# Cross attention: where the mask and the expert biases stand in the load queue

## What was changed

The mask and bias loads, which stood at the end of the queue's work for the batch's second quad (q = 1), now stand in the third's (q = 2), between its queries and keys and its V.

```diff
                     if not (first and q < 2):
                         sp.wait_ge(sc_done, b * UNITS + (q - 1) * QU)
                         load_cross(sp, scratch, held, b, q)
-                    if not (first and q < 2):
-                        sp.wait_ge(pv_done, b * NQUAD + q - 1)
-                        load_cross_v(sp, scratch, held, b, q)
-                    if q == 1:
+                    if q == 2:
                         if not last:
                             if not first:
                                 sp.wait_ge(fill_done, b * TT)
                             sp.dma_start(mask[:], batch_mask(w, b + 1)).then_inc(mask_in, 16)
                         load_biases(sp, b)
+                    if not (first and q < 2):
+                        sp.wait_ge(pv_done, b * NQUAD + q - 1)
+                        load_cross_v(sp, scratch, held, b, q)
```

## The program it belongs to

```python
Q, K, V = heads(query, Wq, bq), heads(key, Wk, bk), heads(value, Wv, bv)   # 16 heads of 16
scores = jnp.einsum('bhqd,bhkd->bhqk', Q, K) / jnp.sqrt(jnp.float32(D))
scores = scores + adj[None, None, :, :]
scores = jnp.where(mask == 0, jnp.float32(-jnp.inf), scores)
weights = jax.nn.softmax(scores, axis=-1)
out = jnp.einsum('bhqk,bhkd->bhqd', weights, V)
...
h1 = jnp.einsum('td,efd->etf', xt, w1) + b1[:, None, :]
h3 = jnp.einsum('td,efd->etf', xt, w3) + b3[:, None, :]
y = jnp.einsum('etf,edf->etd', a, w2) + b2[:, None, :]
```

## Where the time went without the edit

| what | value |
|---|---|
| time, median of 3 | 1881.49 us (1880.4 to 1886.11) |
| profiled execution: time, span | 1886.85 us, 1885.3 us |
| cross-attention stage, 695 to 1220 us: ScalarE busy | 501.47 of 525.00 us |
| the same stage: VectorE busy | 470.98 us |
| the same stage: TensorE busy | 505.97 us |
| the same stage: granted TensorE clock, DMA share | 0.99, 0.36 |
| score matmuls (L702), waiting for the DMA of keys | 11.0 us in 6 waits |

### One profiled run, no edit

The page is one execution under the profiler, slowest core; times in us unless marked ns, Lnnn a source line. Parts: engine busy times, 40 slices in busy tenths (PEclk is TensorE's granted clock), DMA queues, the critical chain, the costliest instruction groups (busy, mean ns, idle before and its releaser), DMA issues. The chain is left out here.

```text
span 1885.3 us, 39159 instructions
## 1 busy us (share of the span) xinstructions
PE 1683.7 (89%) x10116; PEld 1020.2 (54%) x10117; DVE 1343.9 (71%) x3881; ACT 1033.2 (55%) x2063; POOL 591.7 (31%) x702
## 2 busy tenths in 40 slices
PE   4875899999969979999999999958689999999998
PEld 2543455555546655555565566547545455555554
DVE  3665777777627769899899999834455488888884
ACT  1233576676735569899999999924332122222221
POOL 2011122222225411133123213045357255555541
PEclk9997799999989989999999999988789999999999
DMA  3999456555357672334433332257622233333334
GB/s 120 251 273 254 93 104 113 101 103 111 59 164 241 223 214 65 85 67 102 103 90 80 93 95 65 62 178 249 200 78 86 85 51 56 56 56 56 56 50 123
DMA packets 357199, 221.83 MB, mean 118 GB/s; under 512 B 219189, under 2 KB 332734, under 8 KB 357054
## 3 DMA queue, kind: packets, MB, share of 16 engines
q1 hardware_dynamic: 327302, 152.78, 32.1%
q0 software_dynamic: 28032, 66.61, 15.3%
q10 hardware_dynamic: 1792, 1.57, 0.3%
HBM read 142.82 MB, written 80.81 MB: 119 GB/s over the span
## 5 line engine op out<-in xcount | busy, mean ns | idle before, releaser
L747 DVE CUSTOM_DVE_ANT_0 xa_neg<-xa_sc,kx_bias 128x512 f32<-128x512 f32 x512 | 337.1, 687 | 54.2 <-PE xa_sc L702 46.4
L794 ACT ACTIVATE xa_prob<-xa_neg,xa_nmax 128x512 f32<-128x512 f32 x512 | 352.6, 723 | 23.1 <-DVE xa_nmax L747 19.7
L712 PE MATMUL xa_ptp<-k_ident,xa_prob 128*128 128x128 f32 x2048 | 314.3, 276 | 3.0 <-ACT xa_prob L794 1.9
L712 PEld LDWEIGHTS xa_ptp<-k_ident,xa_prob 128*128 128x128 f32 x2048 | 251.4, 142 | 65.8 <-issue 20.6
L1067 DVE CUSTOM_DVE_ANT_0 sa_neg<-sa_sc,kf_causal 128x128 f32<-128x128 f32 (+3 forms) x512 | 231.8, 488 | 73.9 <-PE sa_sc L989 66.0
L2012 PE MATMUL ff_hp<-xk_w,ff_xgT 128*128 x576 | 259.1, 592 | 0.0
L1102 ACT ACTIVATE sa_pT<-sa_ring 128x512 f32<-128x512 f32 (+3 forms) x512 | 201.2, 444 | 101.8 <-PE sa_ring L1028 93.1
L702 PE MATMUL xa_sc<-hx_ks,hx_qs 96*128 96x512 bf16 x512 | 198.8, 389 | 18.5 <-DMA hx_ks<-scratch_parts 11.0
L780 ACT COPY xa_pT<-xa_ptp 128x512 f32<-128x512 f32 x320 | 183.6, 574 | 0.0
L989 PE MATMUL sa_sc<-hs_ks,hs_qs 96*128 96x128 bf16 (+3 forms) x512 | 154.7, 314 | 9.4 <-PEq L80 7.5
L2012 PEld LDWEIGHTS ff_hp<-xk_w,ff_xgT 128*128 128x128 f32 x576 | 103.8, 190 | 103.3 <-issue 103.3
(11 more groups left out here) (242 smaller groups left out, 2921.3 us busy)
## 6 DMA issues: line engine op xcount, KB each, us to landing
scratch_qkv<-ps_qkv SPq DMA_DIRECT2D x32, 384.0 KB, 3.4
scratch_parts<-ps_parts POOLq DMA_DIRECT2D x28, 384.0 KB, 4.0
scratch_parts<-pc_parts POOLq DMA_DIRECT2D x28, 384.0 KB, 2.7
ps_src<-scratch_qkv SPq DMA_DIRECT2D x64, 128.0 KB, 4.3
kx_mask<-in_mask_Bx1xSxS_ik_dram SPq DMA_DIRECT2D x8, 1024.0 KB, 5.6
rt_raw<-in_L_ffn_w_dram SPq DMA_DIRECT2D x16, 512.0 KB, 5.6
hx_qs<-scratch_parts SPq DMA_DIRECT2D x32, 192.0 KB, 2.9
hx_qs<-scratch_parts SPq DMA_DIRECT2D x96, 64.0 KB, 2.7
```

Source lines behind the costliest of these rows:

```text
L712: last = nc.tensor.transpose(ptp[:, i % NPT, kt * P:(kt + 1) * P], prob[:, i % NP_, kt * P:(kt + 1) * P], k["ident"][:])
L747: nc.vector.tensor_tensor_reduce(out=neg[:, j % NA], in0=sc[:, bank_of(j)], in1=bias[:, t], scale=-1.0, scalar=HUGE, op0=ALU.add, op1=ALU. ...
L794: nc.scalar.activation(prob[:, j % NP_], neg[:, j % NA], ACT.Exp, bias=nmax[:, j % NM:j % NM + 1], scale=-1.0).then_inc(prob_done, 1)
```

## A guess before measuring

ScalarE was taken to bound the stage, busy 501 of 525 us. Taking its six longest waits, 9.2 us, from 1881.5 us gave 1872.3 us, rounded up for a rest to 1873 us, range 1868.5 to 1878.5.

## Measured

Change in run time: -0.46%.

| | kernel before | kernel after |
|---|---|---|
| median of 20 runs | 1883.07 us (1879.29 to 1887.82) | 1874.18 us (1868.34 to 1881.10) |
| ratio, 95% interval | | 0.9954, 0.9944 to 0.9964 |
| profiled execution: time, span | 1886.85 us, 1885.3 us | 1870.95 us, 1869.4 us |
| first to last score matmul (L702) | 695.6 to 1219.4 us: 523.8 us | 696.2 to 1208.6 us: 512.4 us |
| TensorE waits for the DMA of keys | 11.0 us in 6 | none |

The change makes the kernel 8.9 us faster by the medians; the ratio of 0.9954 is a gain of 0.46%. The program of every engine but SyncE is the same; SyncE issues the same transfers in another order.

What follows compares the result with a forecast made beforehand.

Steps and rivals of the forecast that it cites:

- ScalarE bounds the stage, so its idle time is the gain: Whole stage: ScalarE is busy 501 of 525 us, so the change is worth what it takes out of ScalarE's idle time.
- The sum: Forecast time from the six longest ScalarE waits: 1881.5 - 9.2 = 1872.3 us, rounded up a little to 1873 us.
- All six waits go, 9.2 us together: Third quad, loop's six batches: longest ScalarE waits of 3.5, 1.0, 2.2, 1.2, 0.8 and 0.5 us should all go.
- Queries and keys go out 2.4 us sooner and no longer share the rings with mask and biases: SyncE's queue, third quad: earlier issue by 2.4 us, and rings no longer shared with 1 MB of mask and 640 KB of biases.
- A rest stays in the batch with the longest wait: Batch with the 3.5 us ScalarE wait, 1.1 us more than the earlier issue alone: sum rounded up a little for a rest.
- The mask and biases can wait: Mask comes about 6 us later, but GpSimd reads it after the third quad has begun; biases are read far later.
- The way to a slower kernel: the wait moves to the fourth quad: Mask and biases still in the rings at the fourth quad's loads: about 3.5 us in six batches, 1893 us; slower 0.03.

## Review

### Why the prediction was right, and where it missed

The forecast was 1873 us (1868.5 to 1878.5) from 1881.5 us, with 84% for faster. Measured were 1874.18 us against 1883.07 us, 20 runs each, a ratio of 0.9954 (0.9944 to 0.9964).

**The main cause.** In each of the loop's six batches the third quad's queries and keys had stood in SyncE's queue behind the loads of 1 MB of mask and 640 KB of biases. That put them late in two ways: they were issued about 2.4 us later, and in the second batch they landed 4.7 to 7.8 us after issue instead of 2.7 to 4.4 us. TensorE waited for them for 11.0 us in all. With mask and biases behind them the six waits are gone, and the time is 8.9 us shorter. Three kernels show that it is this and nothing else of the third quad:

- Eight loads of 256 bytes in the old place hold the queue up as long as mask and biases did. There was no wait, and the kernel took 1873.85 us against 1882.05 us. So the issue time alone is not enough.
- With mask and biases right in front of the fourth quad's queries and keys, six waits for keys, of 9.8 us, came back there, and the time was 1884.43 us against 1881.27 us. So it is the place behind these loads that matters, and not the quad.
- With 512 KB more ahead of the third quad the waits for keys grew to 17.2 us and the time to 1901.33 us against 1882.05 us.

**ScalarE bounds the stage, so its idle time is the gain.** The sum came out, but that ScalarE and not TensorE sets the pace was not shown. ScalarE is busy 501.31 us before and 501.59 us after, and its waits for the row maxima fell from 19.7 to 8.4 us, about what the stage lost (523.8 to 512.4 us). TensorE's busy time, with modelled ends, is as high (504.35 us of the 513.0 us after), and its own waits of 11.0 us give the stage's loss as well.

**All six waits go, 9.2 us together.** Right in the mechanism, and 9.2 against 8.9 us by the medians. That this is so close is in part luck. The one profile of each kernel shows 11.4 us in the stage, 2.2 us more than the sum, since the sum counted only the longest ScalarE wait of each batch. Left out were the short waits beside them (10.2 us with those) and what follows a long wait further on: in the kernel before, the granted clock was 0.80 and 0.82 over the 8 us after the two longest waits of TensorE (3.69 and 2.32 us) and 1.00 after the four of 0.90 to 1.57 us. How much of the 2.2 us this makes was not measured. The profiled execution of before, at 1886.85 us, is 3.8 us above that kernel's median and that of after, at 1870.95 us, 3.2 us below, so the pair of profiles overstates the gain: of their 15.9 us, 5.1 us lie behind the stage, where nothing was changed. Why the medians show less than the stage's 11.4 us stays open.

**Queries and keys go out 2.4 us sooner and no longer share the rings with mask and biases.** Right: the queries were issued 2.6 us after V's issues had ended and then 0.25 us after (second batch). The second effect had no size in the prediction. Over the six batches the last keys landed 12.4 us after the end of V's issues before and 6.8 us after the change, 5.5 us sooner, so more than half of it is not the 2.4 us of the queries' earlier issue.

**A rest stays in the batch with the longest wait.** Wrong, and the term was small. It was argued from 3.5 us against 2.4 us of earlier issue, which leaves out how much sooner the transfers land. In that batch the last keys came 14.2 us after V's issues before and 8.1 us after the change, 6.1 us sooner, and the wait had been 3.7 us. No wait was left.

**The mask and biases can wait.** Right, with less room than before. The mask's reader, GpSimd's fill, began 17.9 us after the mask had landed in the second batch of the kernel before (786.02 and 803.87 us) and 8.7 us after in the kernel after (790.96 and 799.67 us). The mask is issued 4.8 us later there, and its own transfer takes longer, 7.3 us in the median against 5.6 us. One step further down the queue GpSimd did wait for it, 15.2 us in 7 waits.

**The way to a slower kernel: the wait moves to the fourth quad.** It did not, since mask and biases were issued from 784 us and the fourth quad's queries and keys only at 796 us. That the fear was sound is shown by the run that put them 11 us further down (issued at 795 us), directly ahead of those loads: it gave the whole gain back.

**What the pieces are worth.** With only the biases moved behind, the kernel took 1872.86 us and with only the mask moved behind 1872.89 us, both against 1881.27 us (ratios 0.9957 and 0.9955): each gives the whole gain. The traces say why. TensorE comes to the third quad 10.6 to 10.8 us after the end of V's issues, in each of the six batches of each of these kernels, and whatever lands before that costs nothing. When the last keys landed, counted from the same moment (mean of the six batches, one profile each):

| ahead of the third quad's queries and keys | last keys landed |
|---|---|
| nothing (kernel after) | 6.8 us |
| four loads of 256 bytes | 8.0 us |
| eight loads of 256 bytes | 9.2 us |
| biases, 640 KB | 9.3 us |
| mask, 1 MB | 10.4 us |
| mask and biases (kernel before) | 12.4 us |
| mask, biases and 512 KB more | 13.4 us |

So there were 3.8 us to spare, and mask and biases together took 5.5 us. Issue time as long as theirs takes 2.4 us of that by itself. It is not the cause alone, but it is nearly half of the delay. Two things were not tried: the 1.6 MB in a single issue, and the same bytes sent from another engine's queue. So it stays open whether the bytes matter because they stand in the same queue or because they are in flight at all.

**The queue's order.** The Trainium skill, "DMA: Bandwidth & Descriptors", section "Two DMAs through the same engine are not ordered", says that within one queue of a DMA engine descriptors start in order but are pipelined. The landing times here fit that, without showing the order itself: the small transfers behind mask and biases take 4.7 to 7.8 us and ahead of them 2.7 to 4.4 us.

### What to carry to other kernels

A small load with a deadline goes ahead of a big one without, in the same queue; where to put the big one is read from the first moment at which somebody needs what comes behind it, and a place 6 us ahead of the next such load did no harm here, while a place directly ahead of it cost about 9 us. Here the sum came out from the idle time of an engine that is busy nearly all of the stage, taken at exactly the waits that go away. Count first how much time a load has to spare: issue time and bytes ahead of it both eat into it, and a load that is late by a little may need only a part of them taken away.

### What the runs showed of the hardware

A short stall of TensorE can cost more than its length, because the granted clock can fall behind it. The stage took 512.4 us without such waits, 523.8 us with 11.0 us of them in the kernel before, 522.1 us with 10.9 us of them ahead of the fourth quad, and 537.3 us with 17.2 us of them when 512 KB more stood ahead. The clock fell after two, one and five of the six waits for keys. In the kernel before, the stretch before and after the stall of 3.69 us that ends at 793.53 us (columns as in the other windows: window, length, busy us of TensorE, weight loads, VectorE, ScalarE, GpSimd, granted clock, DMA share, GB/s):

```profile
787.00:793.50 6.50, 2.85 (x22) 1.44 (x20) 3.39 (x10) 4.50 (x8) 0.00 (x0) 0.98 0.59 118
793.50:800.00 6.50, 6.47 (x38) 4.66 (x39) 4.03 (x12) 4.19 (x7) 0.00 (x0) 0.76 0.05 5
```

The same two stretches of the kernel after, without a stall:

```profile
787.00:793.50 6.50, 6.50 (x51) 3.83 (x49) 5.99 (x19) 6.44 (x12) 0.00 (x0) 1.00 0.65 229
793.50:800.00 6.50, 6.29 (x48) 4.04 (x45) 6.13 (x19) 6.27 (x13) 1.08 (x2) 1.00 0.53 108
```

The first score matmuls after the stall take 0.61 and 0.63 us, against 0.38 us at full clock, so TensorE ran at the lower of its two levels, 1.2 instead of 2.4 GHz, and became the engine that the others waited for: ScalarE did 4.19 us of work in 6.5 us. The same followed five of the six stalls of 2.59 to 3.17 us with more bytes ahead, and one of the six of 1.30 to 2.27 us with mask and biases ahead of the fourth quad. So with a stall of 3.00 us no fall is seen once, and with one of 2.27 us one is: the length of the stall alone does not decide it. The Trainium skill, "TensorE: Matmul & The Clock Gate", section "Part 1: The HAM clock gate", has the clock at one of two levels by how busy the array has lately been; that agrees with the matmul times of 0.38 and 0.61 us here.

The second thing is what an issue costs. A load of 256 bytes held SyncE's queue for 0.3 us (2.38 us for eight), and these 2.4 us put the keys behind them back by as much (landing at 9.2 instead of 6.8 us). They cost nothing only because the keys had 3.8 us to spare.
